# Expert offsets read one value at a time inside the expert loop, and the last stage of a two-layer transformer written in another order

## The chip, the cores and the metric

The kernel runs on one core of one Trainium2 chip. The metric is the device time of one execution in microseconds (us); less is better. A core has five engines that run their own instruction streams and meet only through semaphores: TensorE (PE, matrix products), VectorE (DVE), ScalarE (ACT), GpSimd (POOL) and SyncE (SP, which here only issues DMAs). PE's stream is dispatched by a sequencer that also executes PE's register instructions; matmuls that it has dispatched wait in a queue and run one behind the other.

## What is computed

Two layers over x of shape (2, 1024, 256): grouped-query attention with rotary embedding, an FP4-quantised linear layer, full attention, and a mixture of experts, each followed by a residual sum and a layer norm. The change touches the last of them alone:

```python
scores = softmax(xf @ gate_w.T)                 # 8 experts
topk_w, topk_i = top_k(scores, 2);  topk_w /= sum(topk_w)
g, u = xf @ wg[e], xf @ wu[e]                   # for each expert e
y = sum over the two chosen e of topk_w * ((silu(g) * u) @ wd[e])
shared = silu(xf @ sg) * (xf @ su) @ sd
x = layernorm(x + y + shared)
```

## The kernel before

`tail` is the last stage. There are two batches b of 1024 rows each. The rows of a batch are scattered by GpSimd into `x_rows[b]` in device memory, grouped by expert and padded to tiles of 128 rows, NJ = 23 tiles per batch. The expert loop runs over the NT2 = 46 tiles of both batches. For tile n, PE turns the tile (`turn`, L2241), multiplies by the gate and up weights of the tile's expert (`gate_up`, L2257), turns the product (`turn_h`, L2265) and multiplies by the down weights (`down`, L2273). ScalarE copies the turned tile out of PSUM (L2176), applies Silu (L2183) and copies the result (L2189); VectorE multiplies gate and up (`product`, L2337) and copies the turned product (`keep_h`, L2342). SyncE loads tile n + 8 and stores result n (`e_rows`).

Which expert a tile belongs to is known only at run time. VectorE writes a column offset per tile to `starts_at[b]` (L619), and PE must have the offset of tile n in a register before `gate_up(n)` and `down(n)`, whose weight operands are `wgu[:, kk, bass.ds(offset[n], C)]` and `wd[:, bass.ds(offset[n], C)]`. `starts(b)` (L2248) reads the 23 offsets of a batch with one instruction.

After the stores of a batch, GpSimd gathers its rows back, 16 indirect DMAs per batch (`fetch`, L2156), eight for `s_back[b][0]` and eight for `s_back[b][1]`. `mix(b, q, k)` (L2352) adds two gathered tiles of expert choice k into the sum, `statistics` (L2359) takes the norm's sums, `Norm.scale` (L323 to L328) turns them into factors, `finish` (L2364) applies them, and SyncE stores the output. For batch 0 most of `mix` is done inside the expert loop, in iterations 36 to 45.

The shared expert is computed in four chunks c of 512 rows, each in two halves: `shared(2c)` and `shared(2c + 1)` on PE (L2218), Silu on ScalarE (L2171), the product on VectorE (L2323), then `shared_down(c)` on PE (L2229) and `shared_sum(c)` on VectorE (L2331). Chunks 0 and 1 come before the loop, 2 and 3 behind it. All engines are in order; the order in the source is the order on the engine, and a semaphore wait stops everything behind it on that engine. `shared(n)` on PE waits for the products of halves 0 to n - 2, `shared_down(c)` for those of halves 0 to 2c + 1.

`value_load` is used elsewhere in the kernel already, once per layer on PE, to read one flag into a register with its bounds checked (L803 and L1200).

Of the kernel before, what the change touches and what calls it, by code (L numbers as in the profile page):

```python
# [16 lines left out]
C = 256  # L17
T = 1024
NB = 2
# [10 lines left out]
EXPERTS = 8  # L30
INNER = 128
SHARED = 2
NJ = (2 * T + EXPERTS * (P - 1)) // P
# [36 lines left out]
def build(nc, a, out):  # L70
    ctx = ExitStack()
    with ctx:
# [132 lines left out]
        starts_at = [route_mem[0:1, 708 + 24 * b:732 + 24 * b].bitcast(I32) for b in range(NB)]  # L205
# [15 lines left out]
        starts = []  # L221
# [1861 lines left out]
        def tail(route, bank_free):  # L2083
# [4 lines left out]
            NT2 = NB * NJ  # L2088
# [10 lines left out]
            offset = {}  # L2099
# [107 lines left out]
            def _(pe):  # L2207
                def shared(n):
                    c, e = n // 2, n % 2
                    if n >= 2:  # L2210
                        pe.wait_ge(s_mul_s, n - 1)
                    if n == 4:
                        pe.wait_ge(s_e, BEFORE + NT2)
                    if n == 5:
                        pe.wait_ge(s_h, BEFORE + NT2)
                    for bank, w in zip(shared_banks(e), (sg, su)):
                        for kk in range(2):
                            last = nc.tensor.matmul(ps[:, bank, :], w[:, kk, e * P:(e + 1) * P],  # L2218
                                                    xTs[c // 2][:, kk, c % 2 * CH:(c % 2 + 1) * CH],
                                                    start=kk == 0, stop=kk == 1)  # L2220
                    last.then_inc(s_gu_s, 1)

                def shared_down(c):
                    pe.wait_ge(s_mul_s, 2 * c + 2)
                    if c == 2:
                        pe.wait_ge(s_hT, BEFORE + NT2)
                    for t in range(CT):
                        for e in range(SHARED):
                            last = nc.tensor.matmul(ps[:, down_bank(c) + t // 2, t % 2 * C:(t % 2 + 1) * C],  # L2229
                                                    shared_h[:, c % 2, e, t * P:(t + 1) * P], sd[:, e, :],  # L2230
                                                    start=e == 0, stop=e == SHARED - 1)
                    last.then_inc(s_down_s, 1)
# [9 lines left out]
                                                   x_slot[:, n % 8, kk * P:(kk + 1) * P], ident[:, :])  # L2242
                    last.then_inc(s_tx, 1)

                def starts(b):

                    pe.wait_ge(route.s_starts, b + 1)
                    _, values = nc.values_load_multi_w_load_instructions(  # L2248
                        starts_at[b][0:1, 0:NJ], engines=(mybir.EngineType.PE,), min_val=0, max_val=(EXPERTS - 1) * C,
                        skip_runtime_bounds_check_because="VectorE takes the minimum with the last expert's offset")  # L2250
                    for j in range(NJ):
                        offset[b * NJ + j] = values[j]

                def gate_up(n):
                    pe.wait_ge(s_xT, BEFORE + n + 1)
# [24 lines left out]
                bank_free(pe)  # L2280
                route.project(pe, 3, 1)
                shared_down(0)
                starts(0)
                shared(2)
                shared(3)
                for m in (2, 3):
# [5 lines left out]
                turn(1)  # L2292
                pe.wait_ge(s_expert_w, 16 * len(expert_weights["experts"]))
                for n in range(NT2 + 2):
                    if n < NT2:
                        gate_up(n)
                    if n == 3:
                        route.ranks(pe, 1)
                    if n == 12:
                        starts(1)  # L2300
                    if n >= 2:
                        down(n - 2)
                    if n + 2 < NT2:
                        turn(n + 2)
                    if 1 <= n <= NT2:
                        turn_h(n - 1)
                shared(4)
                shared(5)
                shared(6)
                shared_down(2)  # L2310
                shared(7)
                shared_down(3)

            @on("vector")
            def _(dve):
# [10 lines left out]
                def shared_sum(c):  # L2326
                    dve.wait_ge(s_down_s, c + 1)
                    if c == 2:
                        route.sent(dve, 1)
                    bank = down_bank(c)  # L2330
                    vec.tensor_tensor(summed(c // 2)[:, c % 2 * CT:(c % 2 + 1) * CT, :],  # L2331
                                      ps[:, bank:bank + 2, :].rearrange("p k (t n) -> p (k t) n", n=C), x_of(c),
                                      ALU.add).then_inc(s_sum_s, 1)
# [10 lines left out]
                def mix(b, q, k):  # L2344

                    dve.wait_ge(s_back[b][q // 2], 16 * TPB)
                    if k == 0:
                        dve.wait_ge(s_sum_s, 2 * b + q // 2 + 1)
                    else:
                        dve.wait_ge(s_mixed, 2 * TPB * b + 4 * q + 2)  # L2350
                    for t in (2 * q, 2 * q + 1):
                        vec.scalar_tensor_tensor(out=summed(b)[:, t, :], in0=picked[:, k, t, :],  # L2352
                                                 scalar=share[:, k, b * TPB + t:b * TPB + t + 1], in1=summed(b)[:, t, :],
                                                 op0=ALU.mult, op1=ALU.add).then_inc(s_mixed, 1)

                def statistics(b, q, slot):
                    dve.wait_ge(s_mixed, 2 * TPB * b + 4 * q + 4)
                    for t in (2 * q, 2 * q + 1):
                        last = vec.bn_stats(stats[:, slot, t % CT, :], summed(b)[:, t, :])  # L2359
                    return last  # L2360
# [23 lines left out]
                route.shift(dve, 1)  # L2384
                route.choose(dve, 1)
                shared_sum(1)
                for n in range(NT2 + 1):
                    if n < NT2:
                        product(n)
                    if n >= 1:  # L2390
                        keep_h(n - 1)
                    if n == 3:
                        route.positions(dve, 1)
                    if 36 <= n < 40:
                        mix(0, (n - 36) // 2, n % 2)
                    if n in (40, 41):
                        statistics(0, n - 40, 0)
                    if 42 <= n < 46:
                        mix(0, 2 + (n - 42) // 2, n % 2)
                shared(4)  # L2400
                statistics(0, 2, 1)
                shared(5)
                early = Norm(dve, NB, s_end, None, 0, 2)
                early.k.then(statistics(0, 3, 1))
                shared(6)
                early.scale()
                shared_sum(2)
                shared(7)
                finish(0, 0, 0)
                finish(0, 1, 1).then_inc(s_o, 1)  # L2410
                for q in (0, 1):
                    for k in range(2):
                        mix(1, q, k)
                statistics(1, 0, 0)
                late = Norm(dve, NB + 1, s_end, None, 0)
                late.k.then(statistics(1, 1, 0))
# [46 lines left out]
        route = Route()  # L2463
# [116 lines left out]
```

## Time and profile before

| | us |
|---|---|
| median of 3 runs | 723.56 |
| lowest, highest | 717.87, 724.49 |
| the profiled execution | 717.87 |
| its span, first to last instruction | 716.1 |
| PE busy in the span | 641.2 (90%) |
| expert loop, first `gate_up` to the last `down` | 589.5 to 671.7 |
| rest of the stage behind the loop | 672.3 to 716.1 |

The profile is of one execution. Times inside it are us from the start of its span, durations in the rows are us or, where marked, ns. An engine's idle time matters only where the chain of work that ends last passes through it. The granted clock of PE is 1.00 at full speed (2.4 GHz) and 0.50 at half (1.2 GHz).

### The profile page before, as it was taken

What the parts mean: (1) busy time and instruction counts of PE and PEld (TensorE: products, weight loads), DVE (VectorE), ACT (ScalarE), POOL (GpSimd) and SP (SyncE); (2) the same over time, 40 slices, a digit from 0 to 9 for tenths busy, and PEclk for the clock granted to TensorE, in tenths of its full rate; (3) what the DMA queues carried; (4) which work ended last, traced back from release to release, by engine and by line L of the source; (5) the groups of instructions that cost most, each with busy time, mean ns of one, the idle gap of its engine ahead of it and who ended that gap; (6) DMA issues with size and microseconds to landing.
All of it is one profiled execution on the core that took longest, in us unless ns stands there. A gap on an engine that the chain in (4) does not pass through costs nothing.

```text
span 716.1 us, 11106 instructions
## 1 busy us (share of the span) xinstructions
PE 641.2 (90%) x3703; PEld 300.5 (42%) x3703; DVE 389.1 (54%) x977; ACT 406.0 (57%) x609; POOL 234.4 (33%) x254
## 2 busy tenths in 40 slices
PE   4998899999998989899979999999999988999970
PEld 1554522222332344544422222252434577778540
DVE  1478613533397598969451333338565644335477
ACT  0235686888777852544448888858765115555300
POOL 0002532443333233213441344514125403426260
PEclk9999597999999999989898999999999989999995
DMA  8600143322123900000415545425571304668241
GB/s 275 169 0 13 42 75 56 52 49 48 34 49 63 325 10 0 0 16 0 72 35 84 89 81 83 80 45 83 84 221 52 125 9 148 199 186 256 83 148 64
DMA packets 54715, 62.69 MB, mean 88 GB/s; under 512 B 10711, under 2 KB 41428, under 8 KB 54500
## 3 DMA queue, kind: packets, MB, share of 16 engines
q1 hardware_dynamic: 51579, 53.50, 32.0%
q0 software_dynamic: 3072, 8.39, 3.9%
q8 instruction: 34, 0.56, 0.3%
q14 instruction: 30, 0.24, 0.1%
HBM read 28.79 MB, written 18.35 MB: 66 GB/s over the span
## 4 chain that ended last, share of the span: by engine, by line
PE 61%; DVE 14%; SPq 11%; ACT 7%; issue 5%; DMA 2%; POOL 1%; DVEq 0%; ACTq 0%; POOLq 0%
PE ps L1390 14%; PE ps L1373 12%; PE ps L2257 5%; ACT probs L1467 5%; PE ps L2218 4%; PE ps L1770 4%; SPq L1086 3%; PE ps L2273 3%; SPq L1061 2%; SPq L1093 2%; PE ps L456 2%; PE ps L1783 2%; PE ps L2229 2%; PE ps L712 2%; PE ps L1757 2%
## 5 line engine op out<-in xcount | busy, mean ns | idle before, releaser
L1467 ACT ACTIVATE probs<-ps 128x1024 f32<-128x1024 f32 (+1 forms) x320 | 276.2, 964 | 75.2 <-PE ps L1373 74.9
L1373 PE MATMUL ps<-ops_mem 99*128 99x512 bf16 (+3 forms) x768 | 166.7, 339 | 13.0 <-issue 6.8
L1390 PE MATMUL ps<-probs,vstat 128*32 128x512 f32 (+3 forms) x1536 | 168.3, 511 | 7.6 <-DVE raw L1274 6.2
L1476 POOL TENSOR_SCALAR_AFFINE_SELECT probs<-probs 128x512 f32<-128x512 f32 x128 | 85.2, 666 | 218.3 <-ACT probs L1467 217.7
L1373 PEld LDWEIGHTS ps<-ops_mem 99*128 99x128 bf16 x768 | 58.7, 99 | 159.3 <-ACT probs L1467 83.6
L1274 DVE COPY raw<-ps 128x512 f32<-128x512 f32 x32 | 22.1, 690 | 145.7 <-PE ps L1390 145.6
L1390 PEld LDWEIGHTS ps<-probs,vstat 128*32 128x32 f32 x1536 | 31.4, 109 | 71.7 <-issue 50.0
L2257 PE MATMUL ps<-parts_mem,probs 128*128 x184 | 47.4, 380 | 0.0
L630 POOL DMA_INDIRECT x_rows<-xres,w1qkv x32 | 32.5, 1014 | 45.5 <-DVE w1qkv L614 36.5
L2156 POOL DMA_INDIRECT parts_mem<-e_rows,w1qkv x32 | 32.1, 1003 | 43.5 <-DMA e_rows<-probs 34.3
L887 POOL TENSOR_TENSOR parts_mem<-parts_mem 128x512 bf16<-128x512 f32 x12 | 13.7, 1155 | 70.7 <-DVE probs L956 57.8
L1770 PE MATMUL ps<-ops_mem,w1qkv 128*128 128x512 f32 x64 | 34.6, 667 | 0.1
L1932 POOL TENSOR_TENSOR parts_mem<-probs,parts_mem 128x512 bf16<-128x512 f32 x16 | 18.5, 1162 | 47.9 <-ACT parts_mem L1898 47.9
L712 PE MATMUL ps<-yT,probs 128*128 128x512 f32 x48 | 26.8, 685 | 7.2 <-DMA yT<-in_xT 7.2
L816 ACT COPY ops_mem<-ps 128x512 f32<-128x512 f32 x12 | 7.0, 584 | 45.0 <-PE ps L736 45.0
L2257 PEld LDWEIGHTS ps<-parts_mem,probs 128*128 128x128 f32 x184 | 31.4, 190 | 2.5
L2273 PE MATMUL ps<-parts_mem,probs 128*128 x92 | 27.9, 384 | 4.1 <-DVE probs L2342 2.4
L2337 DVE TENSOR_TENSOR probs<-probs,ps 128x128 f32<-128x128 f32 x46 | 13.2, 286 | 31.9 <-ACT probs L2183 31.2
L1286 DVE TENSOR_TENSOR yT<-raw,den 128x512 f32<-128x512 f32 x32 | 26.0, 814 | 1.1
L2183 ACT ACTIVATE probs<-ps 128x128 f32<-128x128 f32 x46 | 12.8, 278 | 24.2 <-PE ps L2257 24.2
L2171 ACT ACTIVATE probs<-ps 128x512 f32<-128x512 f32 x8 | 4.8, 597 | 36.2 <-PE ps L2218 36.2
L1281 DVE STREAM_TRANSPOSE den<-raw 128x512 f32<-128x512 f32 x32 | 22.7, 708 | 3.4 <-DMA yT<-in_zeros 2.8
(212 smaller groups left out, 911.1 us busy)
## 6 DMA issues: line engine op xcount, KB each, us to landing
ops_mem<-parts_mem SPq DMA_DIRECT2D x276, 64.0 KB
x_rows<-in_blank SPq DMA_DIRECT2D x2, 2944.0 KB, 16.6
vres<-x_rows SPq DMA_DIRECT2D x46, 128.0 KB, 2.4
e_rows<-probs SPq DMA_DIRECT2D x46, 128.0 KB, 2.0
ops_mem<-parts_mem SPq DMA_DIRECT2D x66, 32.0 KB
yT<-in_xT SPq DMA_DIRECT2D x4, 512.0 KB, 9.4
xres<-in_x SPq DMA_DIRECT2D x1, 2048.0 KB
rope<-in_rope SPq DMA_DIRECT2D x1, 1024.0 KB
```

Source lines behind the costliest of these rows:

```text
L630: nc.gpsimd.indirect_dma_start(out=x_rows[b], out_offset=bass.IndirectOffsetOnAxis(ap=slots[b][:, k * TPB + t:k * TPB + t + 1], axis=0), i ...
L712: last = nc.tensor.matmul(ps[:, A + AT[m, n] % 2, :], w0qkv[:, kk, n * P:(n + 1) * P], xT0[:, kk, m * CH:(m + 1) * CH], start=kk == 0, sto ...
L1286: nc.vector.tensor_tensor(yT[:, i, c * CH:(c + 1) * CH], raw[:, :], den[:, :], ALU.mult).then_inc(s_y, 1)
L1373: last = nc.tensor.matmul(ps[:, bank, o:o + CH - lo], kT[0:KDIM, buf, h if kh == GH else 0, kt * P:(kt + 1) * P], qT[0:KDIM, buf, h, c * C ...
L1390: last = nc.tensor.matmul(ps[32 * h:32 * h + 32, AV, lo:CH], vstat[:, i % 2, kt, h if kh == GH else 0, :], probs[:, s % PRING, h, 0:CH - l ...
L1467: nc.scalar.activation(o, banks, ACT.Exp, scale=score_scale).then_inc(s_exp, 1)
L1476: nc.gpsimd.affine_select(out=block_, in_=block_, compare_op=ALU.is_ge, fill=0.0, base=0, pattern=[[0, GH], [1, P]], channel_multiplier=-1 ...
L1770: last = nc.tensor.matmul(ps[:, A + n % 2, :], w1qkv[:, kk, n * P:(n + 1) * P], xT1[:, kk, :], start=kk == 0, stop=kk == 1)
L2156: nc.gpsimd.indirect_dma_start(out=picked[:, k, t, :], out_offset=None, in_=e_rows[b], in_offset=bass.IndirectOffsetOnAxis(ap=slots[b][:, ...
L2218: last = nc.tensor.matmul(ps[:, bank, :], w[:, kk, e * P:(e + 1) * P], xTs[c // 2][:, kk, c % 2 * CH:(c % 2 + 1) * CH], start=kk == 0, sto ...
L2257: last = nc.tensor.matmul(ps[:, 2 + n % 2, 0:C], xT_slot[:, n % 2, kk, :], wgu[:, kk, bass.ds(offset[n], C)], start=kk == 0, stop=kk == 1)
L2273: nc.tensor.matmul(ps[:, 4 + n % 2, 0:C], hT_slot[:, n % 2, :], wd[:, bass.ds(offset[n], C)], start=True, stop=True).then_inc(s_d, 1)
```

## The change

Four things are edited, all in `tail`.

1. `starts` no longer reads 23 offsets with one instruction. It reads one per `value_load`, up to eight in a row, each with its bounds checked at run time, and each into a register of its own.
2. The reading moves. Before, batch 0 was read ahead of `shared(2)` and batch 1 in iteration 12. Now it stands at the head of iterations 0, 8, 16, 23, 31 and 39, ahead of that iteration's `gate_up`: 8, 8, 7, 8, 8 and 7 values.
3. The mixing of batch 0 on VectorE moves from iterations 36 to 45 to iterations 31 to 38, its statistics to iterations 39 to 42.
4. Behind the loop, VectorE finishes batch 0 right after `shared(4)` instead of after `shared(7)`, and `shared(7)` comes after the first mixing of batch 1. PE does `shared_down(2)` ahead of `shared(6)` instead of behind it.

```diff
-                def starts(b):
-
-                    pe.wait_ge(route.s_starts, b + 1)
-                    _, values = nc.values_load_multi_w_load_instructions(
-                        starts_at[b][0:1, 0:NJ], engines=(mybir.EngineType.PE,), min_val=0, max_val=(EXPERTS - 1) * C,
-                        skip_runtime_bounds_check_because="VectorE takes the minimum with the last expert's offset")
-                    for j in range(NJ):
-                        offset[b * NJ + j] = values[j]
+                def starts(n):
+
+                    b, j = n // NJ, n % NJ
+                    if j == 0:
+                        pe.wait_ge(route.s_starts, b + 1)
+                    for m in range(j, min(j + 8, NJ)):
+                        offset[b * NJ + m] = pe.value_load(starts_at[b][0:1, m:m + 1], min_val=0, max_val=(EXPERTS - 1) * C)
...
-                starts(0)
...
                 for n in range(NT2 + 2):
+                    if n < NT2 and n % NJ % 8 == 0:
+                        starts(n)
                     if n < NT2:
                         gate_up(n)
                     if n == 3:
                         route.ranks(pe, 1)
-                    if n == 12:
-                        starts(1)
...
-                shared(4)
-                shared(5)
-                shared(6)
-                shared_down(2)
-                shared(7)
-                shared_down(3)
+                for c in (2, 3):
+                    shared(2 * c)
+                    shared(2 * c + 1)
+                    shared_down(c)
...
+                MIX = NT2 - 15
...
-                    if 36 <= n < 40:
-                        mix(0, (n - 36) // 2, n % 2)
-                    if n in (40, 41):
-                        statistics(0, n - 40, 0)
-                    if 42 <= n < 46:
-                        mix(0, 2 + (n - 42) // 2, n % 2)
+                    if MIX <= n < MIX + 8:
+                        mix(0, (n - MIX) // 2, (n - MIX) % 2)
+                    if MIX + 8 <= n < MIX + 12:
+                        q = n - MIX - 8
+                        stats_done = statistics(0, q, q // 2)
+                        if q == 3:
+                            early = Norm(dve, NB, s_end, None, 0, 2)
+                            early.k.then(stats_done)
                 shared(4)
-                statistics(0, 2, 1)
-                shared(5)
-                early = Norm(dve, NB, s_end, None, 0, 2)
-                early.k.then(statistics(0, 3, 1))
-                shared(6)
                 early.scale()
-                shared_sum(2)
-                shared(7)
                 finish(0, 0, 0)
                 finish(0, 1, 1).then_inc(s_o, 1)
+                shared(5)
+                shared_sum(2)
+                shared(6)
                 for q in (0, 1):
                     for k in range(2):
                         mix(1, q, k)
+                shared(7)
                 statistics(1, 0, 0)
```

PE at the head of iteration 8, in the changed kernel. `TENSOR_LOAD` is the load of a register, `ISA` stands for a register instruction without a name here; before the change the row `L2264` (then L2265, `turn_h`) was followed directly by the two `gate_up` products.

```order
L2241 MATMUL ps<-ident,vres 128x128 x2
L2264 MATMUL ps<-ident,probs 128x128
L2251 TENSOR_LOAD w1qkv
L2251 ISA x2
L2251 TENSOR_LOAD w1qkv
L2251 ISA x2
L2251 TENSOR_LOAD w1qkv
L2251 ISA x2
L2251 TENSOR_LOAD w1qkv
L2251 ISA x2
L2251 TENSOR_LOAD w1qkv
L2251 ISA x2
```

Eight such pairs stand in a row there, and the same block stands at the head of five other iterations, 46 pairs in all. The form of one pair is that of the flag's `value_load` at L1200.

PE in iteration 12, before the change:

```order
L2257 ISA
L2257 MATMUL ps<-parts_mem,probs 128x256
L2257 ISA
L2257 MATMUL ps<-parts_mem,probs 128x256
L2248 TENSOR_LOAD w1qkv
L2273 ISA
L2273 MATMUL ps<-parts_mem,probs 128x256
```

The one `L2248 TENSOR_LOAD` carried 23 values; it is gone from here, and so is its twin ahead of `shared(2)`.

VectorE behind the loop, before the change (`TENSOR_TENSOR probs<-probs,ps 128x512` is a product of the shared expert, `x8` of L2364 the whole `finish` of batch 0, `x8` of L2352 the first mixing of batch 1):

```order
L2331 TENSOR_TENSOR xres<-ps,xres 128x1024
L2323 TENSOR_TENSOR probs<-probs,ps 128x512
L2364 TENSOR_SCALAR yT<-yT,mean_vars,norm_small 128x256 x8
L2352 SCALAR_TENSOR_TENSOR xres<-parts_mem,w1qkv,xres 128x256 x8
L2359 BN_STATS stats<-xres 128x6 x4
```

and after it:

```order
L2360 TENSOR_SCALAR yT<-yT,mean_vars,norm_small 128x256 x8
L2319 TENSOR_TENSOR probs<-probs,ps 128x512
L2327 TENSOR_TENSOR xres<-ps,xres 128x1024
L2319 TENSOR_TENSOR probs<-probs,ps 128x512
L2348 SCALAR_TENSOR_TENSOR xres<-parts_mem,w1qkv,xres 128x256 x8
L2319 TENSOR_TENSOR probs<-probs,ps 128x512
L2355 BN_STATS stats<-xres 128x6 x4
```

`finish` of batch 0 has moved ahead of three of the four shared products, and the last of them now stands behind the mixing.

## Rows read from the trace of the kernel before

**Rows 1.** The page's parts on engines and the chain that ended last.

```profile
PE 641.2 (90%) x3703; PEld 300.5 (42%) x3703; DVE 389.1 (54%) x977; ACT 406.0 (57%) x609; POOL 234.4 (33%) x254
...
PE 61%; DVE 14%; SPq 11%; ACT 7%; issue 5%; DMA 2%; POOL 1%; DVEq 0%; ACTq 0%; POOLq 0%
```

**Rows 2.** Timeline of PE in iterations 11 to 12: start, duration, instruction, idle before.

```profile
609.17 1.03 PE L2257 MATMUL ps<-parts_mem,probs 128*128 x4
610.04 0.59 PE L2273 MATMUL ps<-parts_mem,probs 128*128 x2
...
610.79 1.03 PE L2257 MATMUL ps<-parts_mem,probs 128*128 x4
613.48 0.48 PE L2273 MATMUL ps<-parts_mem,probs 128*128 x1 [1.66 <-issue]
```

**Rows 3.** The 23-value loads: ns min/median/max, first and last start.

```profile
L2248 PEldq TENSOR_LOAD <-w1qkv x2: 2231/2548/2866, 562.9 to 610.3; - x2
```

**Rows 4.** The flag's `value_load` on PE, line L1200, same columns.

```profile
L1200 PEldq TENSOR_LOAD <-flag x1: 317/317/317, 370.0 to 370.0; - x1
L1200 PEldq FUSED_REGOPS  x1: 162/162/162, 370.4 to 370.4; - x1
L1200 PEldq SEQ_ASSERT  x1: 18/18/18, 370.7 to 370.7; - x1
```

**Rows 5.** The same for line L803.

```profile
L803 PEldq TENSOR_LOAD <-flag x1: 547/547/547, 76.6 to 76.6; - x1
L803 PEldq FUSED_REGOPS  x1: 165/165/165, 77.2 to 77.2; - x1
L803 PEldq SEQ_ASSERT  x1: 24/24/24, 77.5 to 77.5; - x1
```

**Rows 6.** Stretches: us, busy of each engine, granted clock, DMA share, GB/s.

```profile
370.40:374.50 4.10, 0.00 (x0) 0.03 (x1) 1.28 (x3) 0.62 (x1) 2.29 (x2) 1.00 0.13 22
374.60:381.40 6.80, 6.73 (x28) 2.02 (x30) 0.00 (x0) 4.50 (x6) 1.90 (x3) 0.50 0.56 92
289.30:292.70 3.40, 3.40 (x11) 2.28 (x10) 2.57 (x5) 3.16 (x8) 1.16 (x1) 0.50 0.00 0
613.50:628.80 15.30, 15.30 (x83) 13.07 (x83) 4.99 (x18) 8.32 (x27) 4.87 (x5) 1.00 0.50 164
```

**Rows 7.** Timeline of PE: under the first load, and in iteration 23.

```profile
563.34 3.62 PE L2229 MATMUL ps<-parts_mem,probs 128*128 128x256 f32 x16
...
630.19 0.44 PE L2241 MATMUL ps<-ident,vres 128*128 128x128 f32 x2 [1.39 <-DMA vres<-x_rows]
```

**Rows 8.** The gathers of batch 0: the eighth, the last, their landing, VectorE's first mixing.

```profile
647.88 1.00 POOL L2156 DMA_INDIRECT parts_mem<-e_rows,w1qkv  x1 [0.30 <-issue]
...
658.31 1.00 POOL L2156 DMA_INDIRECT parts_mem<-e_rows,w1qkv  x1 [0.31 <-issue]
...
DMA to landing us min/median/max: 3.8/4.2/4.7
...
655.36 0.87 DVE L2352 SCALAR_TENSOR_TENSOR yT<-parts_mem,w1qkv,yT 128x256 f32<-128x256 f32 x2
```

**Rows 9.** Timeline of PE behind the loop.

```profile
672.29 10.54 PE L2218 MATMUL ps<-yT,parts_mem 128*128 128x512 f32 x24 [0.55 <-ACT probs L2189]
682.66 3.62 PE L2229 MATMUL ps<-parts_mem,probs 128*128 128x256 f32 x16
```

**Rows 10.** Timeline of VectorE behind the loop.

```profile
676.63 0.69 DVE L2323 TENSOR_TENSOR probs<-probs,ps 128x512 f32<-128x512 f32 x1 [5.73 <-ACT probs L2171]
...
684.16 0.64 DVE L323 BATCH_NORM_AGGREGATE mean_vars<-stats 128x2 f32<-128x6 f32 x8
...
687.07 1.23 DVE L2331 TENSOR_TENSOR xres<-ps,xres 128x1024 f32<-128x1024 f32 x1
...
690.99 2.72 DVE L2364 TENSOR_SCALAR yT<-yT,mean_vars,norm_small 128x256 f32<-128x256 f32 x8
693.63 3.63 DVE L2352 SCALAR_TENSOR_TENSOR xres<-parts_mem,w1qkv,xres 128x256 f32<-128x256 f32 x8
```

## The prediction

> **What bounds the kernel now.** I read the page's first and fourth parts, then the timelines of the stage that the change touches, engine by engine. PE is busy for 90% of the span and carries 61% of the chain that ended last [rows 1], so what stops PE inside the expert loop is paid in full. In the timeline of PE one iteration takes 610.79 - 609.17 = 1.62 us, and its matmuls follow each other without idle time [rows 2]. The loop is bound by PE, and VectorE, ScalarE and the DMAs follow its pace. Behind the loop the chain alternates between PE and VectorE, and ends in VectorE's norm of batch 1 [rows 9, 10].
>
> **Reading the offsets one by one.** Before, one load brings 23 values in 2.23 us (start 562.9) and in 2.87 us (start 610.3) [rows 3]. The new form stands in the trace twice, as the flag's read: load, a register operation for the two bounds, and an assert. At L1200 the load starts at 370.0 and the assert at 370.7, so one value takes 0.7 us of PE's sequencer [rows 4]; at L803 it runs from 76.6 to 77.5, 0.9 us [rows 5]. The check needs the value that was just loaded and the next load stands behind the assert, so I see no reason for values to overlap. I take 0.8 us, the middle of two equally near rows, and 46 x 0.8 = **36.8 us** (32.2 at 0.7, 41.4 at 0.9).
>
> What of this is hidden? PE runs on with what the sequencer has queued. The load in iteration 12 starts at 610.3, the queued matmuls end at 610.79 + 1.03 = 611.82, and PE starts again at 613.48, 0.31 us after the load's end at 613.17 [rows 2, 3]. The queue held 1.5 us. The new reads stand ahead of `gate_up`, not behind it, so the four matmuls of L2257 (0.87 us of issue, 1.62 less the 0.75 between 610.04 and 610.79) aren't queued yet: some 0.65 us of cover remains. Each inner stop thus costs its reads, less 0.65, plus 0.31: -0.34 us for each of five. The one at the head of iteration 0 has turned tiles ahead of it alone, and gets +0.3. Together -1.4, which leaves 35.4.
>
> **What the old loads gave back.** The first lay under `shared_down(0)`, which keeps PE busy from 563.34 to 566.96 while the load ends at 565.1 [rows 3, 7]: removing it is worth nothing. The second cost the 1.66 us of idle time [rows 2]: -1.7. Further on PE waits 1.39 us for the first tiles of batch 1 [rows 7]. Their scatter is released by `ranks` in iteration 3, behind the first stop and ahead of the next two, so PE reaches them some 11 us later against the scatter than before, and the wait goes: -1.4. Nothing else is near there. Sum so far 35.4 - 1.7 - 1.4 = **32.3 us**.
>
> **TensorE's clock.** A stop of eight reads leaves PE idle for 6.4 - 0.34 = 6.1 us, one of seven for 5.3. The nearest row: PE stood still from 370.4 to 374.5, and then ran 374.6 to 381.4 at 0.50, 6.8 us at 1.2 GHz in which it was busy for 6.73 us [rows 6]. Another low stretch lasted 3.4 us, also with PE busy throughout [rows 6]. After the stop of 1.66 us the clock stayed at 1.00 [rows 6], so short stops escape it. The six new stops are all longer than the 4.1 us. The loop is PE's own time, so 6.8 us at half the clock lose 3.4 us and 3.4 us lose 1.7. I take 2.5 for each, between the two because part of a low stretch may fall into the longer idle time: 6 x 2.5 = **15 us** (0 if the clock holds, 20.4 if each is like the row at 374.6).
>
> The Trainium skill, "TensorE: Matmul & The Clock Gate", section "What's actually happening", says: "the default state is throttled, and activity releases the throttle." The row at 374.6 agrees with it. Another page, "DMA: Bandwidth & Descriptors", section "Latency and other measured facts", puts the floor of a tensor load at about 600 ns; the rows here have 317 and 547 ns. By the page's figure the 46 reads would take an estimated 4 to 5 us more than I count.
>
> **Mixing earlier.** The slot of iteration 31 lies 5 x 1.62 = 8.1 us ahead of the first mixing at 655.36, at 647.2, and the stop at the head of iteration 31 moves it to 653.3. The eighth gather is issued at 647.88 and lands 3.8 to 4.7 us later, at 651.7 to 652.6 [rows 8]: in time, by less than 2 us, and only thanks to the stop. The second half is needed in iteration 35, at 653.7 + 6.1 = 659.8, or 662.3 with the clock's loss, and lands after 658.31 + 4.2 = 662.5. VectorE, and behind it `product`, `keep_h` and so PE, waits there for 0 to 3 us: I take **+1**. The mixing's 0.87 us per iteration fits into VectorE's slack as it did before.
>
> **Behind the loop.** Relative to the loop's end, a half of the shared expert takes 10.54 / 3 = 3.5 us on PE [rows 9]. `shared(4)` is multiplied at 676.63. Then come the factors (687.07 - 684.16 = 2.9) and `finish` (2.6), so `shared(5)` is multiplied at about 682.8 instead of when PE is through at 679.3. `shared_down(2)` waits for that, and PE stands from 679.4 to 683.5, 4.1 us, where it used to go on with `shared(6)`. Then 3.6 for `shared_down(2)`, 3.5 for `shared(6)`, 0.8 for Silu: the product at 691.4, the mixing of batch 1 at 692.0 instead of 693.63 [rows 10]. Behind the mixing now stands `shared(7)`'s product, 0.7. Net -0.9. `shared_down(3)` then runs beside the statistics and factors of batch 1 and takes about as long; there is no room to spare. But the 4.1 us of idle time are just those of the row at 370.4 [rows 6], and 6.8 us at half the clock add 3.4 on `shared_down(2)` and `shared(6)`, both on the chain. I take **+2.5** (-0.9 to +3.4). The store of batch 0 leaves earlier and hides as before.
>
> **The sum.** 32.3 + 15 + 1 + 2.5 = 50.8 us. The profiled execution took 717.87, 1.8 more than its span, and is the lowest of the three; with the sum it becomes 768.7. The median is 5.7 higher and would give 774.4. I don't know what those 5.7 are, so I forecast between, **771 us**.
>
> **Rivals.** (a) *The clock holds* in the loop and behind it. For it: stops of 1.4 to 1.7 us did not lower it. Against: the only stop over 4 us was followed by half the clock. 32.3 + 1 to 3 - 0.9 gives 33 to 34 more, 751 to 758. 22%. (b) *The reads are at the upper end and every stop costs a full low stretch*: 41.4 - 4.5 + 20.4 + 2.5 to 3.4, 60 more, 778 to 785. 18%. (c) *Consecutive reads stream.* The 23-value load shows (2231 - 317) / 22 = 87 ns for a further value [rows 3, 4]. If only the first load of a group pays its start and the checks (0.18) stay, a group of eight takes about 2.4 us, six groups 13.8, less 4.5 for cover and the waits given back: +9, and too short for the clock: 727 to 733. Against: the assert stands between one load and the next. 8%. (d) *Faster.* The sequencer's reads stay under the queued matmuls, and what remains is the removed load, the tiles' wait and the shorter end: -1.7 - 1.4 - 0.9, 714 to 720. It decides from where eight values take less than the 0.65 us of cover, 0.08 us each, about the 87 ns of a streaming value. 2%.
>
> **The numbers.** My forecast has 50%: 760 to 780 around 771. The range of 750 to 788 takes in (a) and (b) and leaves out (c) and (d). A change within 1% is about what a measurement of this kernel can't tell from none: faster by more 2%, within 3% (half of (c) and little else), slower 95%.
>
> **What would show it.** In the changed profile: 46 loads of L2251 with median 0.3 to 0.55 us, and six stops of PE of 5 to 7 us, put down to issue, at the heads of iterations 0, 8, 16, 23, 31 and 39; a granted clock of 0.50 behind most of them; no wait for `vres<-x_rows`; at most one short wait of VectorE for a gather around iteration 35; one stop of PE of about 4 us between the second and the third group of the shared expert, where `shared_down(2)` waits for L2319. I am wrong if loads overlap, if a read takes well over 0.9 us inside the loop where DMAs are busy, or if the clock doesn't care for the stops.

## The result and the profile after

The changed kernel takes 763.42 us, the median of 4 runs (761.03 to 766.96); the kernel before took 723.35 beside it (717.87 to 724.49, 4 runs). The ratio is 1.057, 95% interval 1.050 to 1.065: 40 us slower. The ratios here and below leave out executions in a slower state: one of the kernel before (1213 us) and three of e9_loads (725.25, 725.68 and 1379 us); they are not quotients of the medians. The forecast was 771, in a range of 750 to 788. The two profiled executions, 717.87 and 761.64 us, lie 43.8 apart, and the accounts below are made between these two.

The page of the changed kernel, beside [rows 1]: PE does the same 3703 matmuls, and "issue", time in which an engine waits for nothing that the profile shows, went from 5% to 8% of a longer chain.

```profile
PE 661.4 (87%) x3703; PEld 314.1 (41%) x3703; DVE 391.0 (51%) x977; ACT 406.2 (53%) x609; POOL 235.0 (31%) x254
...
PE 57%; DVE 14%; SPq 10%; issue 8%; ACT 5%; DMA 3%; POOL 2%; DVEq 0%; POOLq 0%; ACTq 0%
```

The reads of the changed kernel, beside [rows 3, 4, 5]: 46 of each instruction. A load has a median of 0.30 us, nearer the 0.32 of L1200 than the 0.55 of L803.

```profile
L2251 PEldq TENSOR_LOAD <-w1qkv x46: 294/301/561, 591.4 to 696.1; - x46
L2251 PEldq FUSED_REGOPS  x46: 146/146/152, 591.7 to 696.5; - x46
L2251 PEldq SEQ_ASSERT  x46: 18/18/18, 591.9 to 696.7; - x46
```

What PE waited for from the first stop on (us in total, times, longest). The first row is the reads: six stops, 26.7 us of idle time. The second is the new stop behind the loop, the fourth the wait for the first tiles of batch 1, which is still there [rows 7].

```profile
PE ps L2256 <- issue: 26.7, 6, 5.0
PE ps L2229 <- DVE probs L2319: 6.6, 2, 4.5
PE ps L2272 <- DVE probs L2338: 2.8, 4, 1.5
PE ps L2241 <- DMA vres<-x_rows: 1.6, 1, 1.6
```

The timeline of PE at the head of iteration 8, beside [rows 2]. PE stops for 4.87 us; then the same four products that took 1.03 us in the iteration before take 2.07.

```profile
610.72 1.03 PE L2256 MATMUL ps<-parts_mem,probs 128*128 x4
611.59 0.59 PE L2272 MATMUL ps<-parts_mem,probs 128*128 x2
612.02 0.38 PE L2241 MATMUL ps<-ident,vres 128*128 128x128 f32 x2
612.24 0.27 PE L2264 MATMUL ps<-ident,probs 128*128 128x128 f32 x1
617.38 2.07 PE L2256 MATMUL ps<-parts_mem,probs 128*128 x4 [4.87 <-issue]
```

The granted clock says why. Stretches of the changed kernel, columns as in [rows 6]: half the clock (1.2 GHz) behind the stops at the heads of iterations 8, 23, 31 and 39, and full clock again in between.

```profile
617.40:623.60 6.20, 6.20 (x17) 4.91 (x18) 0.86 (x3) 1.36 (x5) 4.67 (x6) 0.50 0.43 147
623.70:632.70 9.00, 9.00 (x51) 7.90 (x50) 3.18 (x11) 5.14 (x17) 3.21 (x4) 1.00 0.62 190
657.70:661.10 3.40, 3.40 (x11) 2.75 (x10) 0.58 (x2) 1.02 (x3) 0.00 (x0) 0.50 0.13 40
674.80:681.60 6.80, 5.25 (x14) 4.25 (x15) 1.39 (x4) 1.02 (x3) 5.27 (x6) 0.50 0.47 134
695.20:702.10 6.90, 5.26 (x14) 4.26 (x15) 1.24 (x4) 1.02 (x3) 0.00 (x0) 0.51 0.06 19
```

**The account**, by the starts of the iterations, each against its 1.62 us, in the two profiled executions:

| term | forecast | profile after |
|---|---|---|
| six stops, with cover and restart | 35.4 | 28.1 |
| half the clock behind the stops, in the loop | 15 | 12.6 |
| the old load of iteration 12 gone | -1.7 | -1.9 |
| wait for the first tiles of batch 1 gone | -1.4 | +0.2 |
| VectorE waits for gathers | +1 | +0.6 |
| stage behind the loop | +2.5 | +2.5 |
| ahead of the reads, where nothing was edited | 0 | +1.5 |
| sum | 50.8 | 43.6 of 43.8 |

The stops are 5.6 us at the head of iteration 0 and 5.0, 4.0, 4.7, 4.6 and 4.2 at the five others; the stage behind the loop went from 43.9 to 46.3 us. The 1.5 us ahead of the reads are TensorE's clock too: it was low from 579.4 on before and from 579.2 after, for 6.8 us before and for 10.2 after, over code that nobody touched. The time ahead of the loop differs by more than that between executions: in e7_end, which edits nothing ahead of it, the first `gate_up` came at 596.4 instead of 589.5. So the experiments' totals below are medians of several runs, and profiles serve for single stretches.

### The profile page after: what moved, and what is told of

It is laid out like the page before. It is cut to its first block, busy times and chain, and to the rows that moved or that the text cites. A ratio compares the mean times of both kernels' runs of the same rounds, so it can differ in the third digit from the quotient of the medians.

```text
span 759.9 us, 11243 instructions
## 1 busy us (share of the span) xinstructions
PE 661.4 (87%) x3703; PEld 314.1 (41%) x3703; DVE 391.0 (51%) x977; ACT 406.2 (53%) x609; POOL 235.0 (31%) x254
## 4 chain that ended last, share of the span: by engine, by line
PE 57%; DVE 14%; SPq 10%; issue 8%; ACT 5%; DMA 3%; POOL 2%; DVEq 0%; POOLq 0%; ACTq 0%
PE ps L1390 13%; PE ps L1373 11%; PE ps L2256 4%; PE ps L1770 4%; ACT probs L1467 3%; SPq L1086 3%; PE ps L2218 3%; PE ps L2229 3%; PE ps L1783 2%; PE ps L2272 2%; SPq L1061 2%; SPq L1093 2%; PE ps L456 2%; DVE raw L1274 2%; POOL parts_mem L2156 2%
## 5 line engine op out<-in xcount | busy, mean ns | idle before, releaser
L1373 PE MATMUL ps<-ops_mem 99*128 99x512 bf16 (+3 forms) x768 | 164.9, 336 | 12.5 <-issue 6.2
L2256 PE MATMUL ps<-parts_mem,probs 128*128 x184 | 56.6, 437 | 26.7 <-issue 26.7
L2256 PEld LDWEIGHTS ps<-parts_mem,probs 128*128 128x128 f32 x184 | 36.4, 220 | 31.7 <-issue 28.1
L1770 PE MATMUL ps<-ops_mem,w1qkv 128*128 128x512 f32 x64 | 36.5, 699 | 0.2
L2272 PE MATMUL ps<-parts_mem,probs 128*128 x92 | 30.9, 420 | 2.8 <-DVE probs L2338 2.8
L2229 PE MATMUL ps<-parts_mem,probs 128*128 128x256 f32 x64 | 20.7, 495 | 6.6 <-DVE probs L2319 6.6
```

Of the source, the lines that this page charges most:

```text
L1373: last = nc.tensor.matmul(ps[:, bank, o:o + CH - lo], kT[0:KDIM, buf, h if kh == GH else 0, kt * P:(kt + 1) * P], qT[0:KDIM, buf, h, c * C ...
L1770: last = nc.tensor.matmul(ps[:, A + n % 2, :], w1qkv[:, kk, n * P:(n + 1) * P], xT1[:, kk, :], start=kk == 0, stop=kk == 1)
L2256: last = nc.tensor.matmul(ps[:, 2 + n % 2, 0:C], xT_slot[:, n % 2, kk, :], wgu[:, kk, bass.ds(offset[n], C)], start=kk == 0, stop=kk == 1)
L2272: nc.tensor.matmul(ps[:, 4 + n % 2, 0:C], hT_slot[:, n % 2, :], wd[:, bass.ds(offset[n], C)], start=True, stop=True).then_inc(s_d, 1)
```

## The experiments

The first theory is the prediction's: checked single reads stop PE's sequencer, the stops lower the clock, and the rest of the change is small. The rival says that the new order of VectorE and of the end is to blame. The ratio of each run is to the kernel before, with its 95% interval.

**e1_reads: the reads alone.** The kernel before with the new `starts(n)`, one `value_load` per value as in the change, and:

```diff
-                starts(0)
...
+                    if n < NT2 and n % NJ % 8 == 0:
+                        starts(n)
...
-                    if n == 12:
-                        starts(1)
```

> The kernel before with the reads of the change alone (one checked read per value at the head of iterations 0, 8, 16, 23, 31 and 39); the mixing and the order behind the loop stay as before. Theory (the reads stop PE's sequencer and the stops lower TensorE's clock; the rest of the change costs about 2.5 us behind the loop): 37 to 39 us over the kernel before, the stage behind the loop back at 43.9 us. Rival (the loss comes from the new order, with its earlier mixing): under 10 us over before.

762.36 us, ratio 1.054 (1.045 to 1.064), 39.2 us over before. The reads alone make as large a loss as the change. PE's waits show the same six stops, the clock is low for 6.8 us behind each of them, and the end is back at 43.8 us:

```profile
PE ps L2256 <- issue: 27.6, 6, 5.3
```

**e2_old_reads: all but the reads.** The changed kernel with `starts(b)` of before, at its two old places.

> The changed kernel with the two 23-value loads of before, where they stood. Theory: no stops, but the mixing in iteration 31 now comes ahead of its gathers, since the stops were its cover: VectorE waits some 4 us in iteration 31 and some 5 more in iteration 35, and the stage behind the loop has its 46.3 us: 8 to 12 us over before. Rival (the mixing in the loop is free): 2 to 3 us over before.

731.89 us, ratio 1.013 (1.005 to 1.021), 8.7 us over before. In the profiled execution, the slowest of the four, the loop takes 89.9 us where it took 82.75, and the end 47.6. VectorE waits twice for the gathers, where the changed kernel waited once for 1.1 us:

```profile
DVE yT L2350 <- DMA parts_mem<-e_rows,w1qkv: 5.5, 2, 4.7
```

The waits came in the places forecast, at 4.7 and 0.7 us, the second shorter than expected. Here the last gather landed 3.3 us after its issue; in e12_mix it took 5.6 us, and the second wait there was 3.6 us. Why it landed sooner, no run tells. So the change without its reads is slower as well, and e1 + e2 (39.2 + 8.7) add up to more than the change (40.1). The medians alone would leave that open, with intervals of some 6 us to either side; the profiles' loops show two reasons. The early mixing makes the loop 7.2 us longer without the stops and costs 0.6 us with them, so the stops cover it. And in e1_reads every low stretch lasted 6.8 us, where three of the changed kernel's six lasted 3.4.

**e12_mix: the mixing alone.**

```diff
-                    if 36 <= n < 40:
-                        mix(0, (n - 36) // 2, n % 2)
+                    if 31 <= n < 35:
+                        mix(0, (n - 31) // 2, (n - 31) % 2)
...
-                    if 42 <= n < 46:
-                        mix(0, 2 + (n - 42) // 2, n % 2)
+                    if 35 <= n < 39:
+                        mix(0, 2 + (n - 35) // 2, (n - 35) % 2)
```

> The kernel before with the mixing of batch 0 moved to iterations 31 to 38 and nothing else. Theory (the gathers are not there yet, and VectorE holds the loop until they are): PE stops for about 4 to 5 us around iteration 33 and for up to 3 around 37, 6 to 9 us over before. Rival: the mixing's wait is hidden behind VectorE's slack, 0 to 1 us over.

730.74 us, ratio 1.012 (1.006 to 1.018), 8.8 us over before. VectorE waits 8.2 us for gathers, PE stands still for 3.85 us at 651.9 and 2.87 us at 664.9, and the loop is 11.2 us longer, since the clock falls at both stops (653.9 to 660.7 in the second row, and 667.5 to 671.0):

```profile
DVE yT L2352 <- DMA parts_mem<-e_rows,w1qkv: 8.2, 2, 4.6
...
653.90:660.70 6.80, 4.99 (x15) 4.06 (x16) 3.63 (x11) 1.50 (x5) 5.10 (x5) 0.50 0.51 153
```

**e7_end: the order behind the loop alone.**

```diff
-                shared(4)
-                shared(5)
-                shared(6)
-                shared_down(2)
-                shared(7)
-                shared_down(3)
+                for c in (2, 3):
+                    shared(2 * c)
+                    shared(2 * c + 1)
+                    shared_down(c)
```

on PE, and VectorE's order of the change with the last two `statistics` of batch 0 behind `shared(4)`.

> The kernel before with the order behind the loop alone changed (batch 0 finished right after shared(4), shared_down(2) ahead of shared(6)); the reads stay, the mixing stays in iterations 36 to 45, and its last two statistics stay behind the loop. Theory: PE stops for some 5 us between shared(5) and shared_down(2), its clock falls, and the stage takes 2 to 5 us more than 43.9. Rival (finishing batch 0 early shortens the end): 0 to 2 us less.

726.67 us, ratio 1.0058 (1.0027 to 1.0089), 4.3 us over before. PE's timeline behind the loop, beside [rows 9]:

```profile
679.27 8.80 PE L2218 MATMUL ps<-yT,parts_mem 128*128 128x512 f32 x16 [0.55 <-ACT probs L2189]
693.80 6.75 PE L2229 MATMUL ps<-parts_mem,probs 128*128 128x256 f32 x16 [5.73 <-DVE probs L2321]
```

`shared_down(2)` waits 5.73 us for VectorE's product of `shared(5)`, which stands behind the factors and `finish`, and then takes 6.75 us instead of 3.62:

```profile
688.10:693.80 5.70, 0.00 (x0) 0.00 (x0) 5.24 (x20) 0.60 (x1) 4.42 (x5) 0.94 0.33 95
693.80:700.00 6.20, 6.20 (x15) 4.94 (x16) 0.00 (x0) 0.00 (x0) 4.67 (x6) 0.50 0.86 272
```

In the changed kernel the same stop is 4.47 us long; the two statistics that stand ahead of the factors here (0.74 us each) were done in its loop. Not all of this profile's end is the order: it takes 50.6 us against 43.9, and 1.7 of the difference come from a low stretch at its very start (679.5 to 682.9), for which the first two groups took 8.80 us instead of the 7.10 of the changed kernel.

**e4_unchecked: 46 loads without the check.** The changed kernel, each value still by a load of its own:

```diff
-                        offset[b * NJ + m] = pe.value_load(starts_at[b][0:1, m:m + 1], ...)
+                        _, values = nc.values_load_multi_w_load_instructions(
+                            starts_at[b][0:1, m:m + 1], ..., skip_runtime_bounds_check_because=...)
+                        offset[b * NJ + m] = values[0]
```

> The changed kernel with its 46 loads of one value each at the same places, without the bounds check. Theory (a load without a reader behind it doesn't hold the sequencer only if loads overlap; 0.30 us of the 0.66 per value is the load, 0.17 the check's two instructions, the rest gaps): if they don't overlap 0.35 us per value, stops of 2.5 us that leave the clock alone mostly, 18 to 24 us over before. Rival (the check is nearly free): the same as the changed kernel, 40 over before. Second rival (unchecked loads stream at 0.09 us): as with one load per group, 8 to 14 over before.

750.17 us, ratio 1.036 (1.027 to 1.046), 27 us over before. The loads don't overlap: those of the first group start 0.36 us apart, and five of the stops come to 12.6 us (2.7, 3.0, 2.0, 2.2 and 2.6); the sixth runs into a stop of 4.0 us that the gathers cause.

```profile
L2251 PEldq TENSOR_LOAD <-w1qkv x46: 294/304/672, 596.5 to 689.5; - x46
...
PE ps L2259 <- issue: 12.6, 5, 3.0
```

Streaming and a free check are both out: the check is worth the 13 us between this run and the changed kernel. It came out above the 18 to 24 expected, because I had taken stops of 2.5 us for short enough to spare the clock, and four of the five weren't. Length alone doesn't decide: the longest of them, at the head of iteration 8 (first row), was followed by full clock (second row), and the shortest, 2.03 us at the head of iteration 16, by half (third row).

```profile
615.60:618.60 3.00, 0.02 (x1) 0.02 (x1) 0.28 (x1) 0.31 (x2) 2.15 (x3) 1.00 0.76 239
618.60:634.00 15.40, 13.37 (x73) 11.50 (x74) 4.65 (x16) 7.39 (x24) 9.55 (x10) 1.00 0.68 222
634.50:637.90 3.40, 3.40 (x11) 2.65 (x10) 0.58 (x2) 1.02 (x3) 0.00 (x0) 0.50 0.17 56
```

**e3_chunks: one load per group.** The changed kernel, 8, 8, 7, 8, 8 and 7 values by one unchecked load each, at the same six places.

> The changed kernel with each group of 7 or 8 values read by one unchecked load at the same place. Theory (the form is what costs): a group takes about 0.3 + 7 x 0.09 = 0.9 us, a stop of PE about 0.6 us, six of them 3 to 4 us, no lowered clock in the loop; what remains is the end's 2.5 us and waits of the early mixing: 8 to 14 us over before. Rival (the place, not the form, costs): 30 us or more over before.

733.18 us, ratio 1.014 (1.006 to 1.023), 10 us over before. The six loads take 0.59 to 1.45 us, PE has no wait of over 0.9 us that they cause, and what is left is mostly what e2_old_reads has too: the gathers, for which the loop loses 5.9 us at iteration 33 and 3.9 at 37, and the end. So the place alone costs next to nothing: it takes the long form at this place.

**e5_spread: the same checked reads, one per iteration.** Each `starts` is one `value_load`, for the next tile; `starts(0)` stands ahead of `shared(2)`:

```diff
-                    if n < NT2 and n % NJ % 8 == 0:
-                        starts(n)
                     if n < NT2:
                         gate_up(n)
+                    if n + 1 < NT2:
+                        starts(n + 1)
```

> The changed kernel with the same 46 checked reads, but one per iteration, behind that iteration's gate_up and for the next tile (the first ahead of shared(2)). Theory (a read costs only what outlasts the queued matmuls, 1.5 us there against 0.66): no stops in the loop, clock at 1.00, and left are the end's 2.5 us and the waits of the early mixing without its cover, 6 to 12 us over before. Rival (a checked read costs PE its 0.66 us wherever it stands): 30 us or more over before.

731.84 us, ratio 1.013 (1.009 to 1.016), as slow as with the old reads (731.89) and 32 us faster than the change, with the same 46 checked loads. PE has no wait for issue in the loop; the loads themselves have a mean of 0.38 us, and 0.3 to 0.6 where the DMAs are busy. The clock stays at 1.00 up to the first stop that the gathers cause and is low for 3.4 us around its end, 656.7 to 660.1 (inside the last row).

```profile
PE ps L2271 <- DVE probs L2338: 9.8, 5, 4.7
PE ps L2241 <- DMA vres<-x_rows: 1.3, 1, 1.3
PE ps L2241 <- ACT probs L2176: 0.9, 2, 0.6
...
594.00:656.00 62.00, 55.14 (x307) 46.61 (x307) 21.53 (x78) 31.80 (x100) 26.27 (x27) 1.00 0.61 188
656.00:684.00 28.00, 23.31 (x114) 18.97 (x114) 16.59 (x53) 11.67 (x37) 5.32 (x6) 0.94 0.39 121
```

The work that covers a read is `gate_up`'s four products, queued ahead of it. One checked read behind them costs nothing that shows: the loop takes 90.2 us, against 89.9 with the old reads. A read costs what outlasts PE's queue, and eight in a row, ahead of `gate_up`, outlast it by 5 us. This run changes place and number at once; e8_split below puts seven or eight unchecked values behind `gate_up`, which PE's queue covers but for 0.3 us.

**e6_busy: PE is given work for the stops.** Six matmuls ahead of each group:

```diff
+                def keep_busy():
+                    for _ in range(6):
+                        nc.tensor.matmul(ps[:, 7, :], ident[:, :], rope[:, 0, 0:CH], start=True, stop=True)
...
+                        if n == 0:
+                            pe.wait_ge(route.s_shift, 2)
+                        keep_busy()
                         starts(n)
```

> The changed kernel with six matmuls of 128 x 512 f32 into an unused bank queued ahead of each group of reads, so that PE works while its sequencer reads. Their result is used by nothing. Theory (13 us of the loss is the clock after the stops): the stops are filled, each group takes about the same 5 us, the clock in the loop stays at 1.00, and the kernel is 8 to 14 us faster than the changed kernel, 26 to 32 over before. Rival (the low clock costs nothing, or isn't due to the stops): as slow as the changed kernel, or slower by the added matmuls.

757.47 us, ratio 1.048 (1.040 to 1.056), 6 us faster than the change instead of 8 to 14. The clock did what the theory says: the stop at the head of iteration 8 is filled, and the iterations behind it run at full speed.

```profile
611.81 5.32 PE L2247 MATMUL ps<-rope,ident 128*128 128x512 f32 x12
617.39 1.12 PE L2260 MATMUL ps<-parts_mem,probs 128*128 x4 [0.26 <-issue]
...
612.00:618.00 6.00, 5.74 (x15) 2.47 (x15) 0.29 (x1) 0.33 (x2) 4.53 (x5) 1.00 0.54 183
618.00:634.00 16.00, 16.00 (x80) 12.51 (x79) 4.65 (x16) 7.39 (x24) 7.13 (x8) 1.00 0.62 198
```

No iteration directly behind a filled stop is slowed any more, which takes back the 12.6 us of the account, for work that is thrown away. Most of it was lost again. The filled stops at the heads of iterations 8, 16, 23, 31 and 39 are longer, 5.6, 5.2, 6.8, 5.2 and 6.4 us where they were 5.0, 4.0, 4.7, 4.6 and 4.2, 6.6 us more in all; the two longest come behind a wait for tiles (2.1 us) and one caused by the gathers (3.6 us), each followed by half the clock, at which the added matmuls themselves ran. And with iterations 31 to 35 at full speed the gathers are late and cost 4.3 us at iteration 37 instead of 0.6. That leaves 2.3 us, and the loops of the two profiles differ by 2.4 (114.6 against 117.0). So by the profiles the filling is worth 2.4 us of the 6. The end, which is the same code, took 44.4 us here instead of 46.3, without the second of its two low stretches; the remainder is not accounted for.

**e8_split and e9_loads: the two waits that the loop had before.** The first splits batch 1's load over iterations 12 to 14, unchecked, behind `gate_up`; the second changes SyncE's order:

```diff
-                    if n == 12:
-                        starts(1)
+                    if n in (12, 13, 14):
+                        starts(1, 8 * (n - 12), min(8 * (n - 11), NJ))
```

```diff
-                        if j + 8 < NJ:
+                        if j + 8 < NJ or b == 0:
                             load(b * NJ + j + 8)
-                        if b == 0 and j >= NJ - 4:
-                            for n in range(2):
-                                load(NJ + 2 * (j - NJ + 4) + n)
```

> The kernel before with the load of batch 1 split over iterations 12, 13 and 14, 8, 8 and 7 values each in one unchecked load behind gate_up. Theory (a load costs what outlasts 1.5 us of queued matmuls, and 8 values take 0.9 to 1.2 us): the stop of 1.66 us in iteration 12 goes and none comes, 1.7 us less than before. Rival: three stops, 0 to 3 us more.

> The kernel before with SyncE's first loads of batch 1 issued one per step from step 15 on, instead of two per step from step 19, where they stand behind the store of tile 18. Theory (PE's wait of 1.4 us for the first tiles of batch 1 is due to the place of the loads in SyncE's order, since it survived in the changed kernel, where the scatter had 10 us more): the wait goes, 1 to 1.6 us less than before. Rival (the scatter is late): SyncE and the stores behind it now wait for it, the same or slower.

e8_split: 720.36 us against 722.35, ratio 0.997 (0.993 to 1.001); e9_loads: 720.60 against 721.93, ratio 0.998 (0.994 to 1.001). By time neither can be told from no change. In the profiles the mechanisms are plain: the stop of 1.66 us shrinks to 0.3 in the one (first row), and in the other `vres<-x_rows` is gone from the list of PE's waits, and the loop takes 81.0 us instead of 82.75.

```profile
PE ps L2273 <- issue: 0.3, 1, 0.3
```

```profile
PE ps L2270 <- DVE probs L2339: 2.4, 3, 1.5
PE ps L2270 <- issue: 1.6, 1, 1.6
PE ps L2226 <- DVE probs L2320: 1.4, 1, 1.4
```

**e11_fill: the end filled without the wait.** VectorE alone:

```diff
                 early.k.then(statistics(0, 3, 1))
-                shared(6)
                 early.scale()
-                shared_sum(2)
-                shared(7)
+                shared(6)
                 finish(0, 0, 0)
+                shared_sum(2)
                 finish(0, 1, 1).then_inc(s_o, 1)
                 for q in (0, 1):
                     for k in range(2):
                         mix(1, q, k)
+                shared(7)
```

> The kernel before with another order of VectorE behind the loop, PE's untouched: the factors of batch 0 ahead of shared(6), the two halves of finish around shared_sum(2), the first mixing of batch 1 ahead of shared(7). VectorE stands idle for some 2 us ahead of three of the four shared products, and this fills the idle. Theory (what hurts in the changed kernel's end is that shared(5)'s product, for which shared_down(2) waits, stands behind the finish): without that wait the filling gains, 3 to 4 us less than before. Rival (finishing early delays the shared products here too): 0 to 3 us more.

719.10 us, ratio 0.9960 (0.9929 to 0.9991): the expected direction, at 2.8 us a little under the 3 to 4 expected. In the profile the end takes 41.7 us instead of 43.9, although its first three shared halves ran partly at half the clock and took 12.23 us instead of 10.54. Batch 0 is finished earlier than before here too; but the product that `shared_down(2)` waits for stays ahead of it. `shared_down(3)` now waits 3.7 us for VectorE instead of 1.4.

**e10_all: these three together.**

> The kernel before with three edits together: the load of batch 1 in three unchecked parts behind gate_up of iterations 12 to 14, SyncE's loads one per step, and VectorE's order of e11_fill behind the loop. Theory: 1.5 + 1.4 + 4 = 7 us less than before, ratio about 0.99. Rival (the end is bound by the gathers of batch 1, which follow the loop's end): 3 to 4 us less.

716.59 us against 721.93, ratio 0.9919 (0.9889 to 0.9950): 5.3 us faster than the kernel before, where 7 were expected, and the fastest version here. The loop takes 80.0 us. The end takes 41.0 instead of the 39.9 expected, because `shared_down(3)` ran at half the clock behind a stop of 3.5 us and VectorE waited 1.17 us for it.

## Why the prediction held, and where it didn't

The time came out 8 us below the 771 forecast, and the sum 7.2 us below its 50.8 between the two profiles. That it was no further off is in part luck: the reads and the clock were taken 9.7 us too high, the tiles' wait and the stretch ahead of the reads 3.1 us too low.

**What bounds the loop** held. PE sets its pace, and all that stopped it was paid: e1_reads has 27.6 us of stops and the full loss.

**The price of a read** was the right mechanism at the wrong size. I took 0.8 us, between rows of 0.7 and 0.9 [rows 4, 5]; the six groups ran at 0.64 to 0.70 us per value. That makes 28.1 us for the stops against 35.4, the largest miss of the sum. The loads had a median of 0.30 us, and the 0.55 of L803 was the exception, not the other end of an even spread; within the loop single loads reach it (0.56). I should have weighted the shorter row. The estimate by the figure of the Trainium skill, "DMA: Bandwidth & Descriptors", section "Latency and other measured facts", was also added up too low: with the 0.35 to 0.38 us that lie around the load in rows 4 and 5, loads of about 600 ns would have made 7 to 8 us more than I counted, not 4 to 5. The loads here, at 0.30 us, lie below that figure, and the measurement decides. That values don't overlap is shown by e4_unchecked, and the cover by e5_spread: the same reads, one by one behind `gate_up`, cost nothing.

**The clock** held, at 12.6 us against 15: all six stops were followed by half the clock, for 3.4 to 6.8 us each, part of it inside the stop. e6_busy shows the cause by taking it away. What sets the length of a low stretch, the runs don't tell: behind the same stops it was 6.8 us each time in e1_reads, as in the row at 374.6. Where I said that short stops escape it I went by stops of up to 1.7 us, and no further can it be relied on: 2.03 us in e4_unchecked did not escape. I also forecast stops of 5 to 7 us; they were 3.8 to 5.0.

**The wait for the first tiles of batch 1** is the step that failed. I forecast that it would go, since the scatter would have some 11 us more, and it stayed at 1.6 us. The scatter was never what it waited for. SyncE issues the load of tile 23 only in step 19, behind the store of tile 18, and that store is released by iteration 20; in both kernels the loads follow the last of five stores at once. SyncE's timeline in the changed kernel:

```profile
640.82 7.00 SPq L2124 DMA_DIRECT2D e_rows<-probs  x5
647.91 0.88 SPq L2119 DMA_DIRECT2D vres<-x_rows  x2
```

The load lands some 2.4 us later, and PE wants the tile sooner. The wait moves with the loop, whatever delays the loop. e9_loads changes the place in SyncE's queue alone, and the wait is gone. "DMA vres<-x_rows" names the DMA that came last, not what made it late; I had the row that names it and did not follow the queue that issued it.

**The early mixing** was forecast to be in time only thanks to the stops, with 0 to 3 us of waiting in iteration 35. It waited 1.08 us there, once. e12_mix and e2_old_reads take the cover away, and the kernel takes 8.8 and 8.7 us more than before, the latter with the end's new order in it.

**The end** came out at +2.5 us as forecast. The stop of PE ahead of `shared_down(2)` was 4.47 us (4.1 forecast), and the clock was low behind it from 726.0 to 729.4. Two details were off and cancelled: the low stretch was shorter than the 6.8 us I took, and `shared_down(3)`, which I had running beside the statistics with no room to spare, met a second low stretch (739.6 to 743.0), took 5.41 us instead of 3.62 and held VectorE for 1.55 us. The exact match is luck besides: the five other profiles with this same end have it at 44.4 to 47.6 us, 0.5 to 3.8 over the 43.9 of before, with the clock low for different times.

Of the rivals, (c) and (d) were tested by e4_unchecked and are out; (a) fell with the clock rows, and (b) with the size of a read, though its full low stretch behind every stop is what e1_reads has.

What stays open is the 1.5 us ahead of the reads, where low clock lasted 10.2 us instead of 6.8 over the same code. e8_split, e3_chunks and e10_all have 10.2 as well and the others 6.8, e1_reads among them, so it isn't the reads' doing; what decides it, no run here tells.

## What to carry to other kernels

A register read on PE costs what outlasts the matmuls already queued. Put one read behind enough queued work, or read many values with one instruction; a group of checked single reads at the head of an iteration is a stop, and each of the stops here, of 3.8 to 5.3 us, was paid again at half the clock. When a profile names a DMA as the last thing waited for, find the queue that issued it and what stood ahead of it there before saying what would remove the wait. And before pulling work earlier in a balanced loop, check that its data is there without the delay that the same change brings in.

## What the runs showed of the hardware

- One load of a register took 0.29 to 0.69 us here (e6_busy has both ends), of 7 or 8 registers 0.59 to 1.46 us (e3_chunks, e8_split), of 23 registers 2.2 to 2.9 us [rows 3]. The checked form costs PE's sequencer about 0.66 us per value (changed kernel), the unchecked single one 0.36 (e4_unchecked).
- The clock fell behind a stop of only 2.03 us and stayed up behind one of 3.03 us in the same execution (e4_unchecked); it stayed up behind the 1.66 us [rows 2, 6] and one of 3.72 us (e11_fill), and fell behind all six of 3.8 to 5.0 us in the changed kernel. The stop of 2.13 us ahead of `shared_down(3)` stands in seven of the profiles, and the clock fell behind it in six; in e6_busy it stayed up. What decides between such stops, the runs don't tell.
- Low stretches that begin within a stop are partly free: behind the first stop of the changed kernel the clock was low from 596.2, with PE back at 596.6, and behind the one at 671.9 it was low from 674.8 while PE came back at 676.3.
